# Finding the token of every expert slot: one-hot matmuls on TensorE in place of 64 indirect scatters to a table in DRAM

### Which function is being tuned?

```python
def _L0_ffn_ref(x, gate_w, w_gate, w_up, w_down, sh_gate, sh_up, sh_down, se_gate_w):
    ...
    scores = xf @ gate_w.T                      # 4096 x 8
    ew, ei = jax.lax.top_k(scores, TOP_K)       # 2 of 8 experts for each token
    ew = jax.nn.softmax(ew, axis=-1)
    x1 = jax.nn.silu(jnp.einsum('td,ehd->teh', xf, w_gate))
    x3 = jnp.einsum('td,ehd->teh', xf, w_up)
    expert_out = jnp.einsum('teh,edh->ted', x1 * x3, w_down)
    onehot = jax.nn.one_hot(ei, N_EXPERTS, dtype=ew.dtype)
    comb = jnp.einsum('ta,tae->te', ew, onehot)
    routed = jnp.einsum('te,ted->td', comb, expert_out)
    shared = jax.nn.silu(xf @ sh_gate.T) * (xf @ sh_up.T) @ sh_down.T
    sgate = jax.nn.sigmoid(xf @ se_gate_w.T)
    return (routed + sgate * shared).reshape(Bb, Tt, Cc)
...
x = _layernorm(x + _L0_attn_ref(...), axis=-1)
x = _layernorm(x + _L0_ffn_ref(...), axis=-1)
```

### What was edited?

The scatters, the zeroed DRAM table and its load back are gone. The position of a pair is split into its place in the slot tile (`pos & 127`) and the number of the tile (`pos >> 7`). For 64 columns of 128 pairs each, VectorE makes a one-hot row of 128 places (`in_tile`, one instruction for 8 columns) and a row of 72 tiles that holds the token's number in the place of its tile (`of_tile`, one instruction for each column). TensorE multiplies the two for each column and adds all 64 products in one PSUM bank; VectorE copies the sum to `who_all`. The columns are taken in 8 parts of 8. VectorE makes parts 0 and 1 after its work on token tile 3, and so on to parts 6 and 7 after tile 6; TensorE multiplies them after tiles 4 to 7. The row of column numbers that the one-hots are compared with is a further matmul, of ones by a triangle.

```diff
+TABLE_PARTS = 8
+PART = 2 * TT // TABLE_PARTS
+COUNT_COLUMNS_AFTER = 3
+TABLE_AFTER = {3: (0, 1), 4: (2, 3), 5: (4, 5), 6: (6, 7)}
+LOOK_UP_AFTER = {4: (0, 1), 5: (2, 3), 6: (4, 5), 7: (6, 7)}
+WHO_AFTER = 7
...
+        columns = spare[:, 3 * NT * E + 4 * TT:3 * NT * E + 4 * TT + P]
+        in_tile = x_g[:].rearrange("p s d -> p (s d)").rearrange("p (i c m) -> p i c m", i=2, c=PART)
+        of_tile = spare[:, NT * E:NT * E + 2 * PART * NT].rearrange("p (i c n) -> p i c n", i=2, c=PART)
...
+        ps_who, ps_count = ps_hts[:, 1, 0:NT], ps_hts[:, 1, P:2 * P]
...
             for t in range(4):
                 load_tile(t)
-            sp.wait_ge(made, 5)
-            sp.dma_start(table.rearrange("(p n) a -> p (n a)", p=P), zero_table[:]).then_inc(zeroed, 16)
...
-                if t == COVER - 3:
-                    sp.wait_ge(scattered, 16 * 2 * TT)
-                    sp.dma_start(who_all[:], table.rearrange("(p n) a -> p (n a)", p=P)).then_inc(who_in, 16)
...
-            pool.wait_ge(placed, 1)
-            pool.wait_ge(zeroed, 16)
-            pool.sem_inc(passed, 1)
-            for t in range(TT):
-                for v in range(2):
-                    nc.gpsimd.indirect_dma_start(
-                        table, bass.IndirectOffsetOnAxis(ap=col_i[4][:, v, t:t + 1].bitcast(U32), axis=0),
-                        token[:, t:t + 1], None).then_inc(scattered, 16)
-
-            pool.wait_ge(who_in, 16)
+            pool.wait_ge(who_known, 1)
...
+            def look_up(part):
+
+                pe.wait_ge(part_made, part + 1)
+                for c in range(PART):
+                    done = nc.tensor.matmul(ps_who, in_tile[:, part % 2, c, :], of_tile[:, part % 2, c, :],
+                                            start=part == 0 and c == 0, stop=part == TABLE_PARTS - 1 and c == PART - 1)
+                done.then_inc(part_read, 1)
...
+                if t == COUNT_COLUMNS_AFTER:
+                    pe.wait_ge(ranked, 1)
+                    nc.tensor.matmul(ps_count, all_ones[:], tri[:], start=True, stop=True).then_inc(columns_made, 1)
+                for part in LOOK_UP_AFTER.get(t, ()):
+                    look_up(part)
...
-                link(v.scalar_tensor_tensor(out=rows[:, 0], in0=rows[:, 0], scalar=float(NT), in1=rows[:, 1],
-                                            op0=ALU.mult, op1=ALU.add))
-                v.tensor_copy(col_i[4][:], rows[:, 0]).then_inc(placed, 1)
-
-                dve.wait_ge(placed, 1)
+                link(v.tensor_copy(col[0][:], token[:]))
...
+            def table_part(part):
...
+                k, first = part * PART // TT, part * PART % TT
+                if part == 0:
+                    dve.wait_ge(columns_made, 1)
+                    link(v.tensor_copy(columns, ps_count))
+                if part >= 2:
+                    dve.wait_ge(part_read, part - 1)
+                v.tensor_tensor(in_tile[:, part % 2], rows[:, 0, k, first:first + PART].unsqueeze(2).broadcast_to((P, PART, P)),
+                                columns.unsqueeze(1).broadcast_to((P, PART, P)), ALU.is_equal)
+                for c in range(PART):
+                    t = first + c
+                    done = v.tensor_scalar(of_tile[:, part % 2, c, :], columns[:, 0:NT], rows[:, 1, k, t:t + 1],
+                                           col[0][:, t:t + 1], ALU.is_equal, ALU.mult)
+                done.then_inc(part_made, 1)
+
+            def who():
+                dve.wait_ge(part_read, TABLE_PARTS)
+                v.tensor_copy(who_all[:], ps_who).then_inc(who_known, 1)
...
+                for part in TABLE_AFTER.get(t, ()):
+                    table_part(part)
+                if t == WHO_AFTER:
+                    who()
```

More of the change, by code:

```diff
@@ L1100, in feed_forward @@
 def feed_forward(nc, x2, sgu_hi, sgu_lo, sd_hi, sd_lo, wgu, wd, base, y, gu_sb, wd_sb, route, sgate_all, weights, pos,
-                 tile_expert, table, ident, out, passed):
+                 tile_expert, ident, out, passed):
     with ExitStack() as ctx:
@@ L1140, in feed_forward @@
         expert_i = spare[:, 3 * NT * E:3 * NT * E + TT * E].rearrange("p (t e) -> p t e", e=E).bitcast(I32)
-        rows = spare[:, 2 * NT * E:2 * NT * E + 4 * TT].rearrange("p (a k t) -> p a k t", a=2, k=2)
-        zero_table = sb("zero_table", [P, NT], I32)
+        rows = spare[:, 3 * NT * E:3 * NT * E + 4 * TT].rearrange("p (a k t) -> p a k t", a=2, k=2)
         spare_too = x_g[:].rearrange("p s (t e) -> p (s t) e", e=E)
@@ L1184, in feed_forward @@
         made = sem("made")
-        zeroed = sem("zeroed")
         links = sem("links")
@@ L1190, in feed_forward @@
         exp_done = sem("exp_done")
-        placed = sem("placed")
         expert_known = sem("expert_known")
-        scattered = sem("scattered")
+        ranked = sem("ranked")
+        columns_made = sem("columns_made")
+        part_made = sem("part_made")
+        part_read = sem("part_read")
         gu_in = sem("gu_in")
-        who_in = sem("who_in")
+        who_known = sem("who_known")
         xg_in = [sem(f"xg_in{i}") for i in range(4)]
@@ L1310, in _ @@
             after(nc.gpsimd.memset(all_ones[:], 1.0))
-            after(nc.gpsimd.memset(zero_table[:], 0))
             after(nc.gpsimd.affine_select(out=tri[:], in_=all_ones[:], compare_op=ALU.is_gt, fill=0.0, base=0,
@@ L1484, in _ @@
                 if t == 1:
-                    pe.wait_ge(made, 6)
+                    pe.wait_ge(made, 5)
                     pe.wait_ge(visits, 1)
@@ L1727, in count @@
                 link(v.tensor_tensor(big[3], src[:], first[:], ALU.subtract))
-                link(v.tensor_tensor(big[3], big[3], ps_rank.rearrange("p (t e) -> p t e", e=E), ALU.add))
+                v.tensor_tensor(big[3], big[3], ps_rank.rearrange("p (t e) -> p t e", e=E), ALU.add).then_inc(ranked, 1)
+                dve.wait_ge(ranked, 1)
                 return src
@@ L1769, in positions @@
                 v.tensor_copy(tile_expert[:], te).then_inc(expert_known, 1)
+                dve.wait_ge(expert_known, 1)
+            def table_part(part):
[15 more added lines that the diff above has]
+                v.tensor_copy(who_all[:], ps_who).then_inc(who_known, 1)
             x_low(0)
@@ L1809, in moe @@
     y = nc.dram_tensor("y_slots", (SLOTS_ALL, D), F32, kind="Internal").ap()
-    table = nc.dram_tensor("table", (SLOTS_ALL, 1), I32, kind="Internal").ap()
     with ExitStack() as ctx:
@@ L1837, in moe @@
         feed_forward(nc, x2, sgu_hi, sgu_lo, sd_hi, sd_lo, wgu, wd, base, y, gu_sb, wd_sb, route, sgate_all, weights,
-                     pos, tile_expert, table, ident, out, passed)
+                     pos, tile_expert, ident, out, passed)
 def build(nc, x, xT, wkqT, wvT, woT, bq, bk, bv, bo, shg, shu, shd, rw, wgu, wd, out):
```

### Where does the old version spend its time?

The page is one execution under the profiler, slowest core; times in us unless marked ns, Lnnn a source line. Parts: engine busy times, 40 slices in busy tenths (PEclk is TensorE's granted clock), DMA queues, the critical chain, the costliest instruction groups (busy, mean ns, idle before and its releaser), DMA issues. The chain is left out here.

```text
span 2298.1 us, 34596 instructions
## 1 busy us (share of the span) xinstructions
PE 2130.9 (93%) x9524; PEld 1177.7 (51%) x9525; DVE 1212.6 (53%) x2169; ACT 851.8 (37%) x1508; POOL 953.1 (41%) x926
## 2 busy tenths in 40 slices
PE   7999999999999999999999986791899999999997
PEld 5544445445445445445555422470754444445886
DVE  6767665567665566665567723450222222223875
ACT  2355553355553355554355662320111111111332
POOL 1245753454753454754454564427021111112651
PEclk9999999999999999999999998895999999999999
DMA  4230333221433221333221303560132222223762
GB/s 137 65 71 29 94 70 89 80 61 30 100 68 93 80 48 42 98 70 76 95 55 26 75 11 111 197 256 0 53 105 90 91 90 84 90 91 116 228 184 77
DMA packets 96850, 202.83 MB, mean 88 GB/s; under 512 B 26912, under 2 KB 27424, under 8 KB 94752
## 3 DMA queue, kind: packets, MB, share of 16 engines
q1 hardware_dynamic: 83744, 165.04, 24.6%
q0 software_dynamic: 12928, 35.70, 5.7%
HBM read 110.68 MB, written 39.13 MB: 65 GB/s over the span
## 5 line engine op out<-in xcount | busy, mean ns | idle before, releaser
L765 DVE TENSOR_REDUCE max_half<-ps_side 128x1 f32<-128x512 f32 x1024 | 663.5, 683 | 335.4 <-PE ps_side L532 326.1
L683 ACT ACTIVATE probs<-ps_s 128x512 f32<-128x512 f32 x1024 | 573.4, 596 | 485.9 <-PE ps_s L549 391.2
L469 POOL TENSOR_TENSOR acc<-probs 128x512 f32<-128x512 f32 x384 | 484.7, 1289 | 486.5 <-ACT probs L683 480.8
L549 PE MATMUL ps_s<-kq_stack 97*128 97x512 f32 x1024 | 461.5, 454 | 23.5 <-ACT probs L683 14.4
L532 PE MATMUL ps_side<-kq_stack 96*128 96x512 f32 x1024 | 399.8, 401 | 10.9 <-DVE max_half L765 7.2
L549 PEld LDWEIGHTS ps_s<-kq_stack 97*128 97x128 f32 x1024 | 192.6, 189 | 361.0 <-ACT probs L683 222.3
L560 PE MATMUL ps_ctx<-probs,v_sb 128*32 128x512 f32 x2048 | 274.5, 608 | 0.0
L1433 PE MATMUL ps_gu<-gu_sb,xT_e 128*128 x576 | 261.3, 596 | 0.5 <-issue 0.3
L1331 POOL DMA_INDIRECT x_g<-x,who_all x72 | 67.8, 941 | 389.0 <-PE ps_t L1423 325.7
L532 PEld LDWEIGHTS ps_side<-kq_stack 96*128 96x128 f32 x1024 | 195.9, 191 | 44.9 <-DVE max_half L765 13.8
L1433 PEld LDWEIGHTS ps_gu<-gu_sb,xT_e 128*128 128x128 f32 x576 | 103.7, 190 | 107.7 <-issue 107.3
(11 more groups left out here) (194 smaller groups left out, 2477.5 us busy)
## 6 DMA issues: line engine op xcount, KB each, us to landing
kq_stack<-kq SPq DMA_DIRECT2D x192, 256.0 KB, 5.1
y_slots<-y_t SPq DMA_DIRECT2D x72, 256.0 KB, 2.3
res<-inv_rows SPq DMA_DIRECT2D x128, 64.0 KB, 2.0
probs<-x SPq DMA_DIRECT2D x16, 512.0 KB, 5.1
x_r<-x SPq DMA_DIRECT2D x32, 256.0 KB, 3.7
x_t<-x SPq DMA_DIRECT2D x32, 256.0 KB
gu_sb<-wgu SPq DMA_DIRECT2D x8, 1024.0 KB, 14.9
out<-gu_sb SPq DMA_DIRECT2D x32, 256.0 KB, 2.6
```

The lines of the kernel that those rows point to most:

```text
L469: nc.gpsimd.tensor_tensor(acc[:, h, :], probs[:, (loc - 1) % 2, h, :] if j == 1 else acc[:, h, :], probs[:, loc % 2, h, :], ALU.add).then_ ...
L549: nc.tensor.matmul(ps_s[:, (loc * HG + h) % RING, :], k_stack[par][0:3 * HD + 1, h, kt * P:(kt + 1) * P], q_stack[par][0:3 * HD + 1, h, ha ...
L683: nc.scalar.activation(probs[:, loc % 2, h, :], ps_s[:, (loc * HG + h) % RING, :], ACT.Exp, scale=HD ** -0.5).then_inc(probs_ready, 1)
L765: nc.vector.reduce_max(max_half[:, u // 2, u % 2:u % 2 + 1], bank, AX.X).then_inc(side_free, 1)
```

### How long did it take before?

| | before |
|---|---|
| time, median of 3 runs | 2303.1 us (2297.88 to 2305.36) |
| profiled execution | 2299.8 us, span 2298.1 us |
| PE busy | 2130.9 us (93%) |
| DVE busy | 1212.6 us (53%) |
| POOL busy | 953.1 us (41%) |
| ACT busy | 851.8 us (37%) |
| table scatters on POOL | 64, first at 1532.2 us, last at 1612.0 us |

### What was expected?

TensorE was taken to bound the covered tiles, except while the scatters stalled it. 2303 - 64 (stall) + 16 (matmuls) + 1 (VectorE's loss) = 2256 us, range 2243 to 2273 us.

### What happened to the run time?

The edit saved 2.4% of the run time.

| | before | after |
|---|---|---|
| median | 2303.4 us (4 runs) | 2247.1 us (4 runs, 2244.02 to 2250.94) |
| profiled execution | 2299.8 us, span 2298.1 us | 2244.0 us, span 2242.3 us |
| PE busy | 2130.9 us (93%) | 2136.4 us (95%) |
| DVE busy | 1212.6 us | 1238.4 us |
| POOL busy | 953.1 us | 891.7 us |

The ratio after to before is 0.976, 95% interval 0.9738 to 0.9783. The kernel is 56 us faster.

The account below looks back on a forecast made before the run.

Parts of the forecast that it names:

- The main cause: While GpSimd issues the 64 scatters in the covered tiles, no other engine runs from 1565 to 1580 us; scatters taken as cause.
- the strongest rival: Stall belongs to something else there, such as supply of instructions, and stays; only matmuls added, 2320 us; chance of slower 0.04.
- The stall read from the chain: Between transposes of successive covered tiles: 73.28 us across the scatters against 9.11 undisturbed, so 64.2 us given back.
- The price of the matmuls: On TensorE's path in the covered tiles: 64 added fp32 matmuls at 0.25 us each, 16 us in all.
- The bound of 27.5 us: Most the 64 added matmuls could cost, at 0.43 us each as with 256 columns.
- VectorE's part: Eight parts of one compare and eight short instructions, some 3 us a part, 6 us a tile, fitting beside its 2.8 us.
- the loss of 1 to 2 us that was feared: VectorE's added work leaves `hidden` of the next covered tile little slack, so 1 to 2 us may be lost.

### Why was the prediction right?

The change was forecast to bring 2303 us down to 2256 us, within 2243 to 2273 us. It brought it to 2247.1 us, 9 us under the likeliest case.

**The main cause.** 64 indirect scatters, each of 128 single elements of 4 bytes and issued back to back by GpSimd, one each 1.26 us, brought every other engine nearly to a halt. The stage of the 12 covered token tiles took 182.3 us with them and 116.6 us in the kernel before with the scatters taken out and the table filled with fixed token numbers: 65.7 us. The one-hot matmuls that replace them cost 14.2 us of it back, so the stage took 130.8 us. Putting the 64 scatters back into the new kernel, where nobody reads what they write, raised the time from 2247.1 to 2318.1 us. That excludes the strongest rival, that the stall belonged to something else at that place, such as the supply of instructions, and also any dependency on the table.

**The stall read from the chain: right.** The profile named no releaser for those waits, and the size was read as one tile of 73.28 us against one of 9.11 us, 64.2 us. The kernel without scatters showed 65.7 us. Of the 1.5 us between, 0.6 are the tile behind the long one, which took 1632.49 - 1622.76 = 9.73 us, and 0.9 have nothing to do with the scatters: the first `up` of the stage, which ends before they start, took 7.96 us before and 7.04 us in the kernel without them.

**The price of the matmuls: a little too high.** The estimate was 0.25 us for each of the 64, 16 us in all, on the path. The trace has 3.53 us for 16 of them, 0.22 us each, 14.1 us, and they are on the path in full: a tile that took 9.10 us takes 12.68 us. The bound of 27.5 us, from a matmul with 256 columns, was twice the price: the instructions with 72 columns follow each other every 0.11 us and those with 256 every 0.215 us.

**VectorE's part: the instructions were right, the loss wasn't there.** The new work on VectorE is, for every 8 of the 64 columns, one compare of 1024 elements and eight short instructions. The compare took 1.22 us (1.35 was scaled from a smaller one) and the short ones 0.24 us each (0.2 was forecast), 3.1 us together where some 3 us were forecast. But the loss of 1 to 2 us that was feared, 1 us of it in the sum, wasn't there: a tile takes 12.68 us, and 9.10 + 3.53 = 12.63. The matmuls of two such parts give VectorE 3.5 us more in each tile, and it needed no more.

**Where the other microseconds of the miss lie.** In the covered stage 47 us were forecast and 51.5 measured. That is 1.5 us more between the two stages than the stall was read as, 1.8 us cheaper matmuls and about 1 us of VectorE's that wasn't lost. The other 4.9 us of the two profiled spans lie ahead of the stage, in work whose instructions on TensorE didn't change: the first `up` started at 1494.15 us before and 1489.22 us after. In six further kernels, whose work up to there is nearly the same, it started between 1484.6 and 1493.2 us, and the earliest of all was the one that had 64 gathers and a full stall behind it. So that part goes with neither the scatters nor the look-ups. Each of these kernels is seen in one execution, and executions of one kernel differ by as much (2297.9 to 2305.4 us before, 2244.0 to 2250.9 us after), so it may be such spread; whether a part of it comes with the code of the change was not tried. No step of the forecast had these 4.9 us, and its range gave reasons for a longer time only, matmuls at their bound and a stall that stays in part. That the time came out on the shorter side is not to its credit.

**Back-to-back issue is what makes the stall.** Two kernels had scatters further apart. With 64 unread scatters one each 5.8 us, all behind the covered stage, the new kernel took 2251.2 us, and the stage, with none in it, 132.1 us. With 24 inside the stage, only one in flight, one each 2.67 us, it took 2244.8 us, and the stage 132.5 us. But 16 back to back made one tile 6.4 us longer, and each of the next 48 cost 1.30 us. 64 back-to-back gathers of single elements cost as much as 64 scatters (a stage of 201.1 us against 201.6), so it isn't the writing to DRAM. The DMA engines were no limit: their busy share in the stall was 0.02, and the packets kept pace with the issue (992 packets, 32 for each scatter, in a stretch of 39 us with 32 scatters issued). Whether it is the pace or the overlap that counts is not separated: the kernel with one in flight changes both.

**What stays open** is the path on which the other engines were held up. The trace shows its signs: TensorE issued a matmul each 0.70 us or a multiple of it in place of each 0.23 us, and the semaphore update of one of its matmuls came 51.5 us after it. A third sign is in the record itself. Each of these DMAs raises its semaphore by 16, so 64 scatters make 1024 updates. The trace of the kernel with scatters 5.8 us apart has all 1024, that with 24 paced ones has all 384, but before has 163 of 1024, the new kernel with the 64 put back 172, with 16 put back 70 of 256, and with the gathers 158 of 1024. So where engines crept, most updates are missing from the record. Some are missing elsewhere too, without a stall: the new kernel's 64 gathers of result rows near its end have 779 of 1024. The Trainium skill says under "Why a DMA increments its semaphore by 16 and not by 1" of "DMA: Bandwidth & Descriptors" that on GpSimd's path all 16 engines post a 1 whatever the shape; the two full counts agree. Under "The write path" of "NOTIFIC — the notification-queue block" the Trainium skill says that inside the block which sends such records out, producers are held back rather than a record lost. If dense small transfers filled it, that would make engines creep, but the missing records say that something was dropped as well, and no run here shows the block itself. Every time here is from an execution with such records, so no run tells whether the engines would creep as much without them.

### What carries over to other kernels?

When all engines stand still with "issue" or "remote" as the reason while one of them issues small indirect DMAs back to back, take the stall as the price of the stream and read its size from one period of the pipeline against the next. Before the stream is replaced by computation, try to thin it out: one DMA in flight at a time cost nothing here (2.67 us apart, in a stage with 24 of them), whereas 64 at 1.26 us cost 65 to 71 us. But thinning needs room. All 64 at that pace would take about 171 us (an estimate, 64 x 2.67), and in the kernel with the 24 paced ones only 1619.2 - 1525.3 = 94 us lay between the first of them and the first expert matmul, which needs the table; so here it would have delayed the experts, unless a pace between the two also costs nothing, which was not tried. A table of positions made by one-hot matmuls costs what its matmuls stream, 0.22 us each for 128x128 by 72 columns in fp32, if VectorE has 3 us to spare for every 8 of them.

### What did the hardware show that was not expected?

- TensorE, ScalarE and VectorE were held up by DMAs that they had nothing to do with, with the DMA engines at a busy share of 0.02. The cost per scatter was 1.30 us behind the first 16, about the interval of issue (1.26 us), and at 2.67 us apart it could not be told from zero (a stage of 132.5 us against 132.1).
- The semaphore update of a finished matmul, for which ScalarE waited, was recorded 51.5 us late, and ScalarE's instruction started 0.03 us after it. "Remote" as the releaser of a wait stood for this and not for another core.
- TensorE's granted clock fell to 0.50 (1.2 of 2.4 GHz) while TensorE crept, and was 1.00 in every stretch among the paced scatters. It came back only when TensorE was busy again: in the kernel before the first matmuls behind the stall followed each other every 0.43 us in place of 0.23 us, a loss of some 2 us that is part of the 65.
